# Mask added by VectorE on the way out of PSUM, and transposed probabilities copied by ScalarE

**Trace summary.** How to read it: one execution, slowest core, us unless ns; L and a number is a source line. 1 busy time by engine, 2 the same in 40 slices (tenths; PEclk the granted TensorE clock), 3 DMA queues, 4 the chain that set the end, 5 groups by cost and what they waited for, 6 DMA issues and landing times.

```text
span 523.4 us, 10436 instructions
## 1 busy us (share of the span) xinstructions
PE 483.3 (92%) x3577; PEld 418.6 (80%) x3577; DVE 312.5 (60%) x907; ACT 227.2 (43%) x850; POOL 143.9 (27%) x155
## 2 busy tenths in 40 slices
PE   6898999999999999999999899659997999999995
PEld 5577778878878878878877688548896999999994
DVE  4599885556887675887675986846544222222221
ACT  3355654464654555564554454332332223332231
POOL 3435631132513125523125222330213101111011
PEclk9798999999999999999999999978989899999998
DMA  8901886685000001000001000179906999999980
GB/s 252 318 20 51 255 256 212 202 280 190 28 1 1 1 2 43 1 1 1 1 2 43 0 1 3 49 250 354 314 11 227 366 356 337 335 337 337 331 259 16
DMA packets 61682, 79.08 MB, mean 151 GB/s; under 512 B 5370, under 2 KB 53949, under 8 KB 61632
## 3 DMA queue, kind: packets, MB, share of 16 engines
q1 hardware_dynamic: 59808, 74.17, 43.2%
q0 software_dynamic: 1728, 4.23, 2.2%
q10 hardware_dynamic: 96, 0.04, 0.0%
HBM read 55.96 MB, written 22.99 MB: 151 GB/s over the span
## 4 chain that ended last, share of the span: by engine, by line
PE 74%; DVE 19%; issue 3%; ACT 1%; POOL 1%; DVEq 0%; POOLq 0%
PE ps_acc L782 8%; PE ps_acc L968 7%; PE ps_s L968 7%; PE ps_c L978 7%; PE ps_b L978 7%; PE ps_a L719 6%; PE ps_b L729 5%; PE ps_c L813 5%; PE ps_s L760 4%; PE ps_d L705 4%; DVE rowmax L1585 3%; PE ps_b L800 2%; PE ps_c L800 2%; PE ps_s L753 2%; DVE probsT L1621 2%
## 5 line engine op out<-in xcount | busy, mean ns | idle before, releaser
L1084 ACT ACTIVATE probs<-ps_s,nmax 128x128 f32<-128x128 f32 x256 | 90.3, 365 | 84.0 <-DVE nmax L1594 84.0
L611 POOL TENSOR_TENSOR probs<-probs,recip 128x512 f32<-128x512 f32 x64 | 69.0, 1079 | 202.9 <-DVE recip L1608 202.9
L782 PE MATMUL ps_acc<-wout_split,oT 128*128 128x256 f32 x384 | 56.7, 300 | 9.1 <-DVE oT L1626 9.0
L782 PEld LDWEIGHTS ps_acc<-wout_split,oT 128*128 128x128 f32 x384 | 50.1, 199 | 13.7 <-DVE oT L1626 10.8
L1585 DVE TENSOR_REDUCE rowmax<-ps_s 128x4 f32<-128x512 f32 x64 | 44.0, 687 | 23.9 <-PE ps_s L760 22.0
L641 POOL DMA_INDIRECT out_dram<-y_sb,xs_sb x20 | 19.9, 996 | 130.4 <-DVE y_sb L1663 130.4
L719 PE MATMUL ps_a<-x_split,wq_split 128*128 128x512 f32 x192 | 53.4, 414 | 1.3 <-DVE x_split L1230 1.3
L1084 ACT ACTIVATION_READ_ACCUMULATOR probs<-ps_s,nmax 128x1 f32 x256 | 52.4, 205 | 0.0
L1168 ACT ACTIVATE hT<-ps_acc,b_cur 128x128 f32<-128x128 f32 x80 | 22.8, 368 | 53.8 <-PE ps_acc L968 49.1
L705 PE MATMUL ps_d<-ctx_split,wk_split 128*128 128x512 f32 x160 | 41.9, 392 | 2.2 <-DVE wk_split L1264 2.2
L813 PEld LDWEIGHTS ps_c<-probsT,v_sb 128*64 128x64 f32 x512 | 27.7, 138 | 19.4 <-DVE probsT L1621 10.4
(11 more groups left out here) (225 smaller groups left out, 810.9 us busy)
## 6 DMA issues: line engine op xcount, KB each, us to landing
w_sb<-in_L_ffn_W_dram SPq DMA_DIRECT2D x40, 1024.0 KB, 8.1
rows_list<-filling SPq DMA_DIRECT2D x8, 2210.0 KB, 8.4
xs_sb<-rows_list SPq DMA_DIRECT2D x21, 130.0 KB, 4.0
b_sb<-in_L_ffn_b_dram SPq DMA_DIRECT2D x20, 128.0 KB, 8.7
x_sb<-in_x_dram SPq DMA_DIRECT2D x4, 512.0 KB, 6.5
ctx_sb<-in_ctx_dram SPq DMA_DIRECT2D x4, 384.0 KB, 4.0
wq_raw<-in_L_xattn_Wq_dram SPq DMA_DIRECT2D x2, 512.0 KB, 6.2
wout_raw<-in_L_xattn_Wout_dram SPq DMA_DIRECT2D x1, 1024.0 KB, 10.0
```

Source lines behind the costliest of these rows:

```text
L611: pool.tensor_tensor(part, part, over(recip[:, half, :], 2, P), ALU.mult).then_inc(probs_ready, 1)
L782: ins = pe.matmul(ps_acc[:, b * D:(b + 1) * D], oT[:, o, b * P:(b + 1) * P], wout_split[:, w, hp, :], start=(hp == 0 and b % 2 == 0 and i ...
L1084: ins = act.activation(probs[n % 2][:, half * GT + b, :], ps_s[:, half * GP + b * P:half * GP + (b + 1) * P], ACT.Exp, bias=nmax[:, half, ...
```

**Timings so far.**

- median of 3 runs: 525.35 us (521.88 to 525.41)
- profiled execution, own time: 525.28 us
- its span: 523.4 us, 10436 instructions
- TensorE matmuls (PE): 483.3 us busy, 92%
- TensorE weight loads (PEld): 418.6 us, 80%
- VectorE (DVE): 312.5 us, 60%
- ScalarE (ACT): 227.2 us, 43%
- GpSimd (POOL): 143.9 us, 27%
- granted TensorE clock, mean: 0.968 of full speed
- chain of work that ended last: PE 74%, DVE 19%, issue 3%, ACT 1%, POOL 1%

**Reference program.**

```python
x = x + tanh(g_xattn[0]) * xattn(layernorm(x), ctx, mask, ...)
x = x + tanh(g_ffn[0]) * ffn(layernorm(x), ...)      # top-1 router, 8 experts, gelu

def xattn(x, context, mask, g_norm, null_kv, Wq, Wkv, Wout, g_out):
    q = layer_norm(x, g_norm) @ Wq
    k, v = split(context @ Wkv)                      # 16 heads of 64, null key and value first
    sim = einsum('bhid,bhjd->bhij', q, k) * scale
    sim = where(mask, sim, max_neg)                  # the null key is never masked
    attn = softmax(sim)
    out = einsum('bhij,bhjd->bhid', attn, v)
    return layer_norm(out @ Wout, g_out)
```

**Modification.** The two mask matmuls and their operand `head_one` go. VectorE reads the scores from PSUM, adds the mask and writes the sum into the probabilities' buffer in SBUF; its maxima and ScalarE's exponentials then read that buffer, the latter in place. The scores' PSUM is free for the next unit when the mask has been added (`masked`), where it was free after the exponentials. The mask is loaded into all 128 partitions by one DMA, not into two rows by two, and TensorE no longer waits for it. The copy of the transposed probabilities goes from VectorE, where it stood behind the maxima and the router's work, to ScalarE, between the exponentials of the first half and that of the null key. The exponential of the null key leaves the middle of the first half.

```diff
         def _(pe):                       # TensorE, score(n)
                 if n > 0:
-                    pe.wait_ge(exp_done, 2 * n)
-                for h in range(2):
-                    p = slice(h * DH, (h + 1) * DH)
-                    pe.matmul(ps_s[:, h * GP:(h + 1) * GP], head_one[p, :],
-                              mask_bias[p, g * GT:(g + 1) * GT, :].rearrange("p b n -> p (b n)"),
-                              start=True, stop=False, skip_group_check=True)
+                    pe.wait_ge(masked, 2 * n)
                 for b in range(GT):
                     cols = slice(b * P, (b + 1) * P)
                     for h in range(2):
                         p = slice(h * DH, (h + 1) * DH)
                         ins = pe.matmul(ps_s[:, h * GP + b * P:h * GP + (b + 1) * P], qT[p, cols], kT[p, cols],
-                                        start=False, stop=True, skip_group_check=True)
+                                        start=True, stop=True, skip_group_check=True)
...
-            pe.wait_ge(mask_ready, 1)
-            pe.wait_ge(pool_made, HEADS_MADE)
...
         def _(act):                      # ScalarE
-            act.wait_ge(pool_made, 3)
-            for half in range(2):
-                act.dma_start(mask_u8[half * DH:half * DH + 1, :],
-                              mask.rearrange("b n -> (b n)").rearrange("(a n) -> a n", a=1)).then_inc(mask_in, 16)
-
+            act.dma_start(mask_u8[:, :], row_of(mask.rearrange("b n -> (b n)"))).then_inc(mask_in, 16)
+            act.wait_ge(pool_made, 2)
...
             def exponentials(n, half):
                 act.wait_ge(nmax_ready, 2 * n + half + 1)
                 for b in range(GT):
-                    ins = act.activation(probs[n % 2][:, half * GT + b, :],
-                                         ps_s[:, half * GP + b * P:half * GP + (b + 1) * P], ACT.Exp,
-                                         bias=nmax[:, half, b:b + 1], scale=SCALE, accum_out=sums[:, half, b:b + 1])
-                    if half == 0 and b == 1:
-                        act.wait_ge(diff_ready, n + 1)
-                        act.activation(null_exp[:, :, :], null_diff[:, :, :], ACT.Exp).then_inc(null_exp_done, 1)
+                    scores = probs[n % 2][:, half * GT + b, :]
+                    ins = act.activation(scores, scores, ACT.Exp, bias=nmax[:, half, b:b + 1], scale=SCALE,
+                                         accum_out=sums[:, half, b:b + 1])
                 ins.then_inc(exp_done, 1)
+
+            def null_exponentials(n):
+                act.wait_ge(diff_ready, n + 1)
+                act.activation(null_exp[:, :, :], null_diff[:, :, :], ACT.Exp).then_inc(null_exp_done, 1)
+
+            def take_probs(n):
+                for half, bank in enumerate((ps_b, ps_c)):
+                    act.wait_ge(probs_turned, 2 * n + half + 1)
+                    act.activation(probsT[:, half * GT:(half + 1) * GT, :],
+                                   bank[:, :].rearrange("p (j n) -> p j n", j=GT), ACT.Copy).then_inc(pT_ready, 1)
...
             for n in range(UNITS):
                 exponentials(n, 0)
+                if n >= 1:
+                    take_probs(n - 1)
+                null_exponentials(n)
                 if n + 1 < UNITS:
                     take_q(n + 1)
                 exponentials(n, 1)
...
             def maxima(n):               # VectorE
                 for half in range(2):
+                    scores = probs[n % 2][:, half * GT:(half + 1) * GT, :]
                     dve.wait_ge(scored, 2 * n + half + 1)
-                    dve.tensor_reduce(rowmax[:, half, :],
-                                      ps_s[:, half * 512:(half + 1) * 512].rearrange("p (j n) -> p j n", n=P),
-                                      AX_X, ALU.max).then_inc(row_max, 1)
+                    dve.tensor_tensor(scores, ps_s[:, half * GP:(half + 1) * GP].rearrange("p (b n) -> p b n", n=P),
+                                      mask_bias[:, g * GT:(g + 1) * GT, :], ALU.add).then_inc(masked, 1)
+                    dve.wait_ge(masked, 2 * n + half + 1)
+                    dve.tensor_reduce(rowmax[:, half, :], scores, AX_X, ALU.max).then_inc(row_max, 1)
...
-            def take_probs(n):
-                for half, bank in enumerate((ps_b, ps_c)):
-                    dve.wait_ge(probs_turned, 2 * n + half + 1)
-                    dve.tensor_copy(probsT[:, half * GT:(half + 1) * GT, :],
-                                    bank[:, :].rearrange("p (j n) -> p j n", j=GT)).then_inc(pT_ready, 1)
...
             for n in range(UNITS):
                 maxima(n)
                 after_maxima(n)
-                if n >= 1:
-                    take_probs(n - 1)
                 denominator(n, 0)
```

More of the change, by code:

```diff
@@ L80, in flamingo_layer @@
         ident = sb("ident", [P, P])
-        head_one = sb("head_one", [P, P], BF16)
         mask_u8 = sb("mask_u8", [P, B * P], U8)
@@ L268, in flamingo_layer @@
         mask_ready = sem("mask_ready")
+        masked = sem("masked")
         wqn_ready = sem("wqn_ready")
@@ L385, in v_counts @@
             return len(units) - by_dve, by_dve
-        N_ROWS, N_MASK, N_SMALL = 6, 2, 4
-        HEADS_MADE, FILLING_MADE, CONSTANTS_MADE = 8, 17, 25
+        N_ROWS, N_MASK, N_SMALL = 6, 1, 4
+        FILLING_MADE, CONSTANTS_MADE = 13, 21
         HALF = INNER // 2
@@ L545, in _ @@
             make(pool.memset(minus_half[:, :], -0.5))
-            make(pool.memset(mask_u8[:, :], 0.0))
             make(pool.memset(ident[:, :], 0.0))
@@ L550, in _ @@
             power_x(0)
-            make(pool.memset(head_one[:, :], 0.0))
-            for half in range(2):
-                make(pool.memset(head_one[half * DH:half * DH + 1, :], 1.0))
             pool.wait_ge(x_split_ready, 2)
@@ L667, in _ @@
         def _(pe):
-            pe.wait_ge(pool_made, 5)
+            pe.wait_ge(pool_made, 4)
             def turn_x(bank, k):
@@ L910, in _ @@
             keep_busy(x_columns, 1)
-            pe.wait_ge(mask_ready, 1)
-            pe.wait_ge(pool_made, HEADS_MADE)
             for n in range(UNITS):
-                if n == 3 * HP // 4:
-                    pe.wait_ge(mask_ready, 2)
                 score(n)
@@ L1156, in _ @@
                     take_null(n // HP - 1)
+            take_probs(UNITS - 1)
             oT_high(UNITS - 1)
@@ L1306, in _ @@
             dve.wait_ge(mask_in, 16 * N_MASK)
-            dve.wait_ge(pool_made, 3)
             mask_rows(0, GT)
@@ L1581, in maxima @@
                 g, hp = divmod(n, HP)
+                if n == 0:
+                    dve.wait_ge(mask_ready, 1)
+                if n == HP:
+                    dve.wait_ge(mask_ready, 2)
                 nulls = nsn[:, g * GT:(g + 1) * GT, 2 * hp:2 * hp + 2].rearrange("p b h -> p h b")
                 for half in range(2):
+                    scores = probs[n % 2][:, half * GT:(half + 1) * GT, :]
                     dve.wait_ge(scored, 2 * n + half + 1)
-                    dve.tensor_reduce(rowmax[:, half, :],
-                                      ps_s[:, half * 512:(half + 1) * 512].rearrange("p (j n) -> p j n", n=P),
-                                      AX_X, ALU.max).then_inc(row_max, 1)
+                    dve.tensor_tensor(scores, ps_s[:, half * GP:(half + 1) * GP].rearrange("p (b n) -> p b n", n=P),
+                                      mask_bias[:, g * GT:(g + 1) * GT, :], ALU.add).then_inc(masked, 1)
+                    dve.wait_ge(masked, 2 * n + half + 1)
+                    dve.tensor_reduce(rowmax[:, half, :], scores, AX_X, ALU.max).then_inc(row_max, 1)
                     dve.wait_ge(row_max, 2 * n + half + 1)
@@ L1650, in _ @@
                     early_rows()
-            take_probs(UNITS - 1)
             oT_low(UNITS - 1)
```

**Predicted.** TensorE was taken to set the pace in the attention loop, busy 25.82 of 26 us, with room on VectorE and ScalarE. Sum: 525.3 - 6.5 - 2.5 + 1.8 = 517.5 us as stated, range 510.5 to 526.0.

**Effect.** Run time went up by 0.82%.

| | before | changed |
|---|---|---|
| median of 20 runs | 523.01 us | 528.59 us |
| ratio, 95% interval | | 1.0082 [1.0056, 1.0107] |
| profiled execution, own time (span) | 525.28 (523.4) us | 529.44 (527.7) us |
| granted TensorE clock, mean of the profiled execution | 0.968 | 0.955 |
| VectorE busy / ScalarE busy | 312.5 / 227.2 us | 316.0 / 259.2 us |

The change makes the kernel slower by 0.8%, where 1.5% faster was forecast. The medians of the table stand 1.1% apart; the ratio leaves out the changed kernel's two slowest runs (530.70 and 531.91 us) as being in a slow state, and is that of the means of the others, 527.55 and 523.26 us. Both profiled executions took longer than their median, so the two traces show where time went rather than how much in all.

A forecast was written before the change was run, and what follows sets the result against it.

The forecast's parts named there:

- the mask matmuls: TensorE's attention loop: removing each unit's pair saves 0.23 us, 7.4 us over 32 units, 6.5 us counting 28 units.
- a wait of TensorE: Weight loads before the product with the values wait 4.7 us for VectorE's copy of the probabilities; 2.5 us expected back.
- delay: Exponentials of a half start a pass later; late units and the start lose 1 to 2 us in all, 1.8 summed.
- its other side: Copies amid ScalarE's stream make TensorE wait 0.5 us per unit, 16 us against 7.4 saved: 533 us; slower by over 1%: 0.13.
- its load stays: VectorE per unit gains two passes over 512 columns and loses two, about 0.69 us each, so its load is unchanged.
- the copies end in time: ScalarE's copies end 5.5 us after the first score matmul, TensorE needs them at 6.25: about half a us to spare.

**Why the prediction was wrong.**

The prediction put the unchanged kernel's 525.3 us down by 6.5 us for the mask matmuls and by 2.5 us for a wait of TensorE, up by 1.8 us for delay, and came to 517.5 us (these terms add up to 518.1; the 533 us of its other side should be 533.9 in the same way). The measured median is 528.59 us against 523.01.

The main cause of the loss: the two mask passes stand in front of VectorE's maxima and so put off the exponentials, which VectorE itself needs for its softmax denominators before it can go on to the key copy and the router's work.

**The step that failed.** It is the one that priced the delay. It said that VectorE gains two passes and loses two, so its load stays, and that putting the exponentials off by a pass costs 1 to 2 us, because TensorE's need of the copies can still be met. It is true that the load stays (312.5 and 316.0 us busy), and true that the copies end in time in a unit that TensorE paces: at 5.46 us after the scores, where 5.5 was forecast, with TensorE there at 6.11 us. But the delay was only held against TensorE's need. VectorE needs the exponentials itself, for its denominators, ahead of its key copy and the router's work. The passes it lost stood in the time in which it had to wait for them anyway; those it gained stand in front of the maxima and put the exponentials off. Of the 32 units (one pair of heads of four sequences each), counted from 0, VectorE has router work in unit 11; its key copy there started 7.36 us after the scores before and 9.05 us after. Where VectorE sets the pace, TensorE then waits: units 11 and 12 took 23.11 us for 20.24, units 19 and 20 21.70 for 20.25. Between 52 and 330 us VectorE's idle time before denominators rose from 1.9 to 29.3 us, but that total is no measure of the loss: it was 22.2 us with the copies alone moved to ScalarE, and that kernel was faster. What tells is the room left ahead of the key copy, VectorE's wait for TensorE's key projections: 21.5 us before, 38.9 with the copies alone moved, 31.3 with two more passes behind the maxima, 8.8 with such passes in front, 9.6 in the changed kernel.

The runs that show it. With the copies alone moved, an unused VectorE pass put in front of each maximum gave 537.48 us, and the same two passes behind the maxima 521.99, at equal load; in these two the null exponential still stood in the middle of the first half's exponentials, which makes the passes in front dearer than they are in the changed kernel. With the copies moved alone, and a VectorE pass whose result nobody reads put in front of each maximum with the null exponential late as in the changed kernel, the median went from 518.70 to 526.95 us with the mask left on TensorE. By the ratios to the kernel before, 0.9921 and 1.0063, that is 1.42%, or 7.4 us, good to about 1.9 us. The same load behind the maxima (521.99 us, ratio 0.9979) cost 0.58%, 3.0 us, with the same doubt. So of the 7.4 us about 3 are load where VectorE has no room, which is also what units 26 and 27 show (22.39 us with the passes in front or behind, 19.76 without), and 4.4 are that the passes stand in front of what their own engine waits for, together with the late null exponential, whose share of them no run parts off.

**The price of the mask matmuls.** The two matmuls that added the mask run beside each other, and the pair was priced by when the first score matmul starts after it, 0.23 us, 6.5 us in all. Removed alone, it gave 0.44% (2.3 us), and 0.12 us in each unit that TensorE paces. The scores' first weight load ran under the mask matmuls and came into the open.

**The wait of TensorE for the copies.** Of the 4.7 us that weight loads waited for VectorE's copies, 2.5 us were expected back at an unchanged load of VectorE. The copies moved alone gave 0.79% (4.1 us) and the loads' wait fell to 0.4 us, but that kernel also takes two copies per unit off VectorE. At the load of before, with two unused passes behind the maxima, the gain was 0.21% (1.1 us), and its interval just reaches no change. In the changed kernel the loads still waited 3.3 us. So this term was too large as well.

**The sum, redone.** In the prediction's terms, by ratios: 2.3 us back for the mask matmuls where 6.5 was put, 1.1 for TensorE's wait where 2.5 was put. The change lost 0.82% (4.3 us), so delay and its like cost 7.7 us, where 1.8 was put. 4.4 of them are the passes' place in front of the maxima with the late null exponential. 3.3 are left, and they are not settled: exponentials read from PSUM again gave a ratio of 1.0049 for 1.0082, 1.7 us with overlapping intervals. The load of the mask into all 128 partitions wasn't tried alone, but the profiled executions show no delay from it: the first scores started at 20.69 us, before at 21.62. They show where the changed kernel lost against the one with the unused pass in front and the null exponential late: 2.93 us in units 1 and 2, where the granted clock was 0.72 for 0.96 (over 45 to 57 us), and 1.38 in units 11 and 12, where it was 0.62 for 1.00. So a lower clock may be much of what is left, and no run shows whether the change brings it about.

**Changing the order of ScalarE's stream did not help**, though the waits point there: 20.9 us of VectorE's idle time end with the null exponential, which ScalarE takes behind the copies. Taken ahead of them, that wait fell to 5.1 us and the key copy of unit 11 started 8.04 us after the scores, not 9.05; but TensorE's weight loads then waited 9.4 us for the copies, not 3.3, and the ratio was 1.0089, that of the changed kernel within the doubt of 2 us. The passes have made something late in either order. The strongest way to the other side that was named, ScalarE's stream full of copies, did not come about: the copies are the half of the change that pays.

**Clock.** A part of the loss is likely a second effect of the waits. Ahead of unit 12's scores TensorE stood idle for 0.70 us, which end 0.1 us after VectorE's key copy, and then for 1.58 us, until VectorE had written the attention output, and its granted clock was 0.62 over 152 to 156 us, part of that stretch at the 1.2 GHz level and part at 2.4:

```profile
152.00:156.00 4.00, 2.87 (x13) 2.87 (x14) 3.72 (x9) 0.53 (x3) 1.04 (x1) 0.62 0.00 0
```

The twelve output matmuls there took 2.93 us for 1.70, and the unit 13.27 us; in the kernel with the unused pass and the null exponential late, where the clock stayed at 1.00 in this stretch, it took 11.85. What the waits cost and what the clock cost is not parted there. Over 20 runs of the changed kernel those with a mean clock of 0.958 or more took 522.5 to 526.2 us, the others over 527.

**What to carry to other kernels.**

When work moves between places of one engine's stream, equal load is not equal time: ask what the engine itself will wait for next, and whether the work stood inside that wait or now stands in front of what ends it. Check a delay against every consumer, the delayed engine's own next instruction first, and in the units where that engine has the most to do, not in a typical one. And when a change has two halves, price each alone: here the copies' half was worth 0.8% and the mask's half, put on top of it, threw that away twice over. Halves need not add up either: the mask's half alone, with the copies left on VectorE, cost 5.4%. And a wait's total is not its price: one of 20.9 us fell to 5.1, and the time stayed.

**What the runs showed of the hardware.**

- Taking two matmuls of 512 columns (listed with 0.39 us, 0.23 us apart from the next group) out of TensorE's stream gave back 0.12 us, since the next group's first weight load had run under them.
- ScalarE's exponentials of 128 columns (each with its row sum) started every 0.388 us when they read SBUF and every 0.345 when they read PSUM, 43 ns apart, also in the changed kernel with only their source put back to PSUM. Their listed durations do not show it: 393 ns from SBUF, 364 from PSUM before, but 388 from PSUM in that kernel. The Trainium skill, "VectorE: DVE Perf Modes", section "The TRN2 errata — SBUF-src ops pay a fixed extra latency per instruction", gives ScalarE 52 cycles more from SBUF, 43 ns at 1.2 GHz by my division, an estimate. By the starts the traces agree. The same table makes VectorE faster from SBUF by 62 cycles; here a maximum over 512 columns took 686 ns from SBUF and 687 from PSUM, and the measurement decides.
